# A new static order of all engines in the first batch of a graph layer

### Which function is being tuned?

```python
B, N, F = 8, 2048, 128
h = jnp.maximum(_layernorm(x, axis=-1), 0.0)      # x: (8, 2048, 128)
HW = jnp.einsum('bnf,fo->bno', h, W)              # W: (128, 128)
A_norm = jax.nn.relu((A + A.T) * 0.5)             # A = adj: (2048, 2048), one for all batches
D = jnp.sum(A_norm, axis=1)
D_safe = jnp.where(D > 0, D, 1.0)
d_inv_sqrt = jnp.where(D > 0, D_safe ** (-0.5), 0.0)
L_norm = eye - d_inv_sqrt[:, None] * A_norm * d_inv_sqrt[None, :]
out = x + relu(jnp.einsum('nm,bmo->bno', L_norm, HW))
```

### What does the change do?

Only the order of the calls in the lists of TensorE, GpSimd, VectorE and ScalarE in the first part changes, and where the fillers stand and how many they are. The DMA queue's list, the functions and the batches 1 to 7 stay. Fillers: before W40 W20 W32 W6 W6 V8 V8 V7 V2, 129 in all; after W40 V22 V37 V2 V5 V5 V3 V5 V5, 124 in all. The step M0.0 now stands before T1.0, M0.1 before P0.0, P0.3 before T2.0, and P1.0 to P1.2 before T3.0; M1.0 and M1.1 stand behind T3.0. VectorE takes the statistics of the normalization (`statistics_0`) of block 0 behind four sums instead of one, those of blocks 1 to 3 earlier, and `statistics_1` (of batch 1) later. The diff, cut:

```diff
--- before.py
+++ after.py
@@ -245,15 +245,15 @@
             return 2 if k + 1 < NB else 1
 
         PE_ORDER = (
-            "W40 T0.0 T0.1 W20 T0.2 T0.3 T0.4 W32 T1.0 W6 T1.1 W6 P0.0 T1.2 P0.1 T1.3 P0.2 C0 M0.0 M0.1 "
-            "V8 T2.0 M1.0 T2.1 P0.3 T2.2 T2.3 V8 C1 M1.1 V7 T3.0 V2 M2.0 T3.1 P1.0 P1.1 T3.2 T3.3 P1.2 "
-            "C2 P1.3 M2.1 P2.0 T4.0 P2.1 T4.1 P2.2 P2.3 T4.2 C3 M3.0 T5.0 P3.0 P3.1 T5.1 M3.1 P3.2 T5.2 "
-            "C4 P3.3 T6.0 M4.0 T6.1 T6.2 P4.0 P4.1 P4.2 T7.0 P4.3 T7.1 C5 T7.2 P5.0 P5.1 P5.2 P5.3 M5.0 "
-            "M6.0 T8.0 C6 T8.1 C7 M7.0 T9.0 T9.1 P6.0 P6.1 P6.2 T10.0 P6.3 T10.1 C8 T11.0 P7.0 P7.1 "
-            "T11.1 P7.2 T12.0 C9 P7.3 M8.0 P8.0 P8.1 T13.0 M8.1 P8.2 C10 T14.0 P8.3 P9.0 P9.1 C11 P9.2 "
-            "M9.0 P9.3 M9.1 C12 P10.0 P10.1 M10.0 P10.2 P10.3 T15.0 C13 M10.1 M11.0 P11.0 P11.1 P11.2 "
-            "M12.0 P11.3 P12.0 P12.1 C14 P12.2 P12.3 M13.0 P13.0 P13.1 M14.0 P13.2 P13.3 P14.0 P14.1 "
-            "P14.2 P14.3 P15.0 P15.1 P15.2 P15.3 "
+            "W40 T0.0 T0.1 V22 T0.2 T0.3 T0.4 V37 M0.0 V2 T1.0 V5 T1.1 V5 T1.2 M0.1 P0.0 P0.1 T1.3 P0.2 "
+            "P0.3 C0 V3 T2.0 V5 T2.1 V5 T2.2 T2.3 P1.0 P1.1 P1.2 C1 T3.0 M1.0 T3.1 P1.3 T3.2 T3.3 P2.0 "
+            "P2.1 M1.1 C2 P2.2 T4.0 M2.0 T4.1 P2.3 M2.1 T4.2 P3.0 P3.1 P3.2 C3 T5.0 P3.3 M3.0 T5.1 M3.1 "
+            "T5.2 C4 M4.0 T6.0 P4.0 T6.1 P4.1 P4.2 T6.2 P4.3 T7.0 C5 T7.1 T7.2 P5.0 P5.1 P5.2 M5.0 P5.3 "
+            "C6 T8.0 T8.1 P6.0 P6.1 P6.2 T9.0 M6.0 M7.0 T9.1 P6.3 T10.0 C7 M8.0 C8 P7.0 P7.1 T10.1 P7.2 "
+            "T11.0 C9 T11.1 P7.3 P8.0 P8.1 P8.2 P8.3 T12.0 T13.0 M8.1 P9.0 P9.1 C10 T14.0 C11 P9.2 M9.0 "
+            "T15.0 P9.3 M9.1 P10.0 P10.1 C12 P10.2 C13 C14 P10.3 M10.0 M10.1 M11.0 M12.0 P11.0 P11.1 "
+            "P11.2 P11.3 P12.0 P12.1 P12.2 P12.3 P13.0 P13.1 P13.2 M13.0 P13.3 M14.0 P14.0 P14.1 P14.2 "
+            "P14.3 P15.0 P15.1 P15.2 P15.3 "
         ).split()
         steps = [(u[0], *(int(n) for n in u[1:].split("."))) for u in PE_ORDER]
 
@@ -482,8 +482,8 @@
             roots(0)
             g_neg0(0)
             variances(1)
+            gains_0(1)
             roots(1)
-            gains_0(1)
             g_neg0(1)
             roots(2)
             g_neg0(2)
@@ -496,31 +496,31 @@
             roots(5)
             g_neg0(5)
...
@@ -717,192 +717,192 @@
                                                ).then_inc(u_lo_done, 1)
 
             sums(0, 0)
+            sums(0, 1)
+            sums(0, 2)
+            sums(0, 3)
             statistics_0(0)
             aggregate_0(0)
-            sums(0, 1)
-            shifts_0(0)
-            sums(0, 2)
-            sums(0, 3)
             sums(0, 4)
             lo_half(0, 1, 8)
             degree(0)
             positive(0)
+            shifts_0(0)
             diagonal(0)
+            lo_half(0, 8, NB)
+            sums(1, 0)
             diagonal_lo(0)
-            sums(1, 0)
             g_lo0(0)
             sums(1, 1)
-            lo_half(0, 8, NB)
             sums(1, 2)
+            statistics_0(1)
+            statistics_0(2)
+            statistics_0(3)
+            aggregate_0(1)
             sums(1, 3)
             lo_half(1, 2, 9)
-            statistics_0(1)
-            statistics_0(2)
             add_colsums(0)
             degree(1)
-            statistics_0(3)
             positive(1)
-            aggregate_0(1)
+            shifts_0(1)
             diagonal(1)
             sums(2, 0)
+            diagonal_lo(1)
             sums(2, 1)
+            g_lo0(1)
             lo_half(1, 9, NB)
-            diagonal_lo(1)
-            shifts_0(1)
             sums(2, 2)
             sums(2, 3)
+            lo_half(2, 3, 10)
             add_colsums(1)
-            lo_half(2, 3, 10)
             degree(2)
             positive(2)
-            g_lo0(1)
             sums(3, 0)
+            diagonal(2)
             sums(3, 1)
+            diagonal_lo(2)
+            g_lo0(2)
             lo_half(2, 10, NB)
-            diagonal(2)
-            statistics_0(4)
             sums(3, 2)
...
-            diagonal_lo(12)
+            g_lo0(11)
             positive(14)
-            aggregate_1()
-            diagonal(14)
             add_colsums(14)
             degree(15)
+            positive(15)
+            statistics_1(0)
+            g_lo0(12)
+            statistics_1(1)
+            g_lo0(13)
+            aggregate_1()
             diagonal_lo(13)
-            g_lo0(13)
+            diagonal(14)
+            diagonal(15)
             w_lo()
-            positive(15)
-            diagonal(15)
+            g_lo0(14)
             diagonal_lo(14)
-            g_lo0(14)
+            g_lo0(15)
+            diagonal_lo(15)
             shifts_1()
-            diagonal_lo(15)
-            g_lo0(15)
...
@@ -1095,115 +1095,115 @@
             hi_half(0, 1, 8)
             relu_middle_of_0()
             relu_end_of_0()
+            hi_half(0, 8, NB)
+            mirror(0, 0)
             norm_0(0)
             diagonal_hi(0)
             g_hi0(0)
-            hi_half(0, 8, NB)
+            mirror(0, 1)
             relu_first(1)
             hi_half(1, 2, 9)
             relu_rest(1)
-            mirror(0, 0)
             hi_half(1, 9, NB)
-            mirror(0, 1)
-            mirror(1, 0)
+            norm_0(1)
             diagonal_hi(1)
+            g_hi0(1)
+            norm_0(2)
             relu_first(2)
             hi_half(2, 3, 10)
-            norm_0(1)
             relu_rest(2)
-            g_hi0(1)
             hi_half(2, 10, NB)
-            norm_0(2)
-            mirror(1, 1)
-            mirror(2, 0)
-            relu_first(3)
             g_hi0(2)
             diagonal_hi(2)
+            mirror(1, 0)
+            relu_first(3)
             hi_half(3, 4, 11)
             relu_rest(3)
             norm_0(3)
             hi_half(3, 11, NB)
+            mirror(1, 1)
             g_hi0(3)
+            mirror(2, 0)
             diagonal_hi(3)
-            mirror(2, 1)
             relu_first(4)
             hi_half(4, 5, 12)
             relu_rest(4)
...
```

More of the change, by code:

```diff
@@ L498, in _ @@
             roots(6)
+            g_neg0(6)
             variances(3)
-            g_neg0(6)
             gains_0(3)
             roots(7)
+            g_neg0(7)
             roots(8)
-            g_neg0(7)
             g_neg0(8)
             roots(9)
+            roots(10)
             g_neg0(9)
-            roots(10)
+            roots(11)
             g_neg0(10)
-            roots(11)
             variances(4)
@@ L514, in _ @@
             roots(12)
+            roots(13)
             g_neg0(12)
-            roots(13)
             roots(14)
+            g_neg0(13)
+            g_neg0(14)
+            roots(15)
+            scales()
             variances_1()
-            g_neg0(13)
             roots_1()
-            roots(15)
-            g_neg0(14)
-            scales()
             gains_1()
@@ L729, in _ @@
             positive(0)
+            shifts_0(0)
             diagonal(0)
+            lo_half(0, 8, NB)
+            sums(1, 0)
             diagonal_lo(0)
-            sums(1, 0)
             g_lo0(0)
             sums(1, 1)
-            lo_half(0, 8, NB)
             sums(1, 2)
+            statistics_0(1)
+            statistics_0(2)
+            statistics_0(3)
+            aggregate_0(1)
             sums(1, 3)
             lo_half(1, 2, 9)
-            statistics_0(1)
-            statistics_0(2)
             add_colsums(0)
             degree(1)
-            statistics_0(3)
             positive(1)
-            aggregate_0(1)
+            shifts_0(1)
             diagonal(1)
             sums(2, 0)
+            diagonal_lo(1)
             sums(2, 1)
+            g_lo0(1)
             lo_half(1, 9, NB)
-            diagonal_lo(1)
-            shifts_0(1)
             sums(2, 2)
             sums(2, 3)
+            lo_half(2, 3, 10)
             add_colsums(1)
-            lo_half(2, 3, 10)
             degree(2)
             positive(2)
-            g_lo0(1)
             sums(3, 0)
+            diagonal(2)
             sums(3, 1)
+            diagonal_lo(2)
+            g_lo0(2)
             lo_half(2, 10, NB)
-            diagonal(2)
-            statistics_0(4)
             sums(3, 2)
             sums(3, 3)
+            statistics_0(4)
             statistics_0(5)
-            diagonal_lo(2)
-            g_lo0(2)
+            lo_half(3, 4, 11)
             add_colsums(2)
-            lo_half(3, 4, 11)
             degree(3)
@@ L773, in _ @@
             positive(3)
+            statistics_0(7)
+            diagonal(3)
             sums(4, 0)
-            diagonal(3)
-            statistics_0(7)
             sums(4, 1)
-            lo_half(3, 11, NB)
+            g_lo0(3)
             diagonal_lo(3)
             aggregate_0(2)
-            g_lo0(3)
+            lo_half(3, 11, NB)
             sums(4, 2)
             lo_half(4, 5, 12)
-            sums(5, 0)
-            shifts_0(2)
             add_colsums(3)
             degree(4)
```

(150 more changed lines are left out.)

### What does the profiler show before the change?

How to read it: one execution, slowest core, us unless ns; L and a number is a source line. 1 busy time by engine, 2 the same in 40 slices (tenths; PEclk the granted TensorE clock), 3 DMA queues, 4 the chain that set the end, 5 groups by cost and what they waited for, 6 DMA issues and landing times.

```text
span 401.5 us, 7011 instructions
## 1 busy us (share of the span) xinstructions
PE 394.0 (98%) x2601; PEld 212.6 (53%) x2601; DVE 162.1 (40%) x569; ACT 137.1 (34%) x328; POOL 108.7 (27%) x122
## 2 busy tenths in 40 slices
PE   7899999999999999999999999999999999999996
PEld 7776676545444444444444444444444444444454
DVE  1899999732057004610165004700363005600002
ACT  1898998587113110311113111301122111311121
POOL 1022246535044200451045102431045104420011
PEclk9999999999999999999999999999999999999999
DMA  8999999911500150014001130014001210010001
GB/s 246 338 324 342 338 246 211 202 23 55 157 0 28 52 132 0 28 53 128 5 16 38 48 109 0 26 52 131 0 26 52 80 52 0 28 52 28 26 26 54
DMA packets 66938, 37.64 MB, mean 94 GB/s; under 512 B 16481, under 2 KB 65121, under 8 KB 66913
## 3 DMA queue, kind: packets, MB, share of 16 engines
q1 hardware_dynamic: 66912, 37.30, 34.6%
HBM read 25.23 MB, written 8.39 MB: 84 GB/s over the span
## 4 chain that ended last, share of the span: by engine, by line
PE 95%; DMA 1%; DVE 1%; ACT 1%; SPq 0%; issue 0%; DVEq 0%
PE acc L1319 27%; PE acc L1320 27%; PE acc L1321 27%; PE tp L1289 3%; PE acc L1435 3%; PE tp L1302 2%; PE tp L1328 2%; PE tp L1327 2%; PE tp L1326 2%; PE tp L1312 1%; DMA x<-in_x_dram 1%; ACT stage L1003 1%; DVE stage L584 0%; DVE mat L644 0%; ACT mat L1077 0%
## 5 line engine op out<-in xcount | busy, mean ns | idle before, releaser
L1319 PE MATMUL acc<-mat,g 128*128 128x512 f16 x496 | 188.0, 379 | 0.2 <-DVE g L672 0.2
L1321 PE MATMUL acc<-mat,g 128*128 128x512 f16 x496 | 188.0, 379 | 0.0
L1320 PE MATMUL acc<-mat,g 128*128 128x512 f16 x496 | 188.0, 379 | 0.0
L715 DVE SCALAR_TENSOR_TENSOR stage<-stage,acc 128x512 f16<-128x512 f16 x31 | 21.2, 684 | 182.3 <-ACT stage L1091 182.3
L1321 PEld LDWEIGHTS acc<-mat,g 128*128 128x128 f16 x496 | 48.5, 98 | 58.5
L1224 ACT ACTIVATE stage<-tp,y_out 128x128 f32<-128x128 f32 x124 | 35.4, 369 | 119.8 <-PE tp L1328 117.3
L1319 PEld LDWEIGHTS acc<-mat,g 128*128 128x128 f16 x496 | 48.5, 98 | 52.1 <-issue 0.5
L1320 PEld LDWEIGHTS acc<-mat,g 128*128 128x128 f16 x496 | 48.5, 98 | 51.1
L1091 ACT ACTIVATE stage<-acc 128x512 f16<-128x512 f32 x31 | 18.5, 597 | 103.8 <-PE acc L1321 103.8
L534 POOL TENSOR_TENSOR stage<-stage 128x512 f32<-128x512 f32 x15 | 18.9, 1263 | 50.2 <-ACT stage L1224 50.2
L540 POOL TENSOR_SCALAR veps<-mv 128x16 f32<-128x16 f32 x6 | 1.6, 260 | 112.4 <-DVE mv L922 112.4
(11 more groups left out here) (84 smaller groups left out, 354.1 us busy)
## 6 DMA issues: line engine op xcount, KB each, us to landing
out_dram<-stage SPq DMA_DIRECT2D x31, 256.0 KB, 2.3
stage<-in_x_dram SPq DMA_DIRECT2D x8, 512.0 KB, 5.1
mat<-in_adj_dram SPq DMA_DIRECT2D x13, 256.0 KB, 7.4
x<-in_x_dram SPq DMA_DIRECT2D x6, 512.0 KB, 4.8
mat<-in_adj_dram SPq DMA_DIRECT2D x11, 192.0 KB, 7.3
stage<-in_adj_dram SPq DMA_DIRECT2D x3, 512.0 KB, 5.8
stage<-in_adj_dram SPq DMA_DIRECT2D x1, 960.0 KB, 7.2
stage<-in_adj_dram SPq DMA_DIRECT2D x1, 896.0 KB, 9.6
```

The lines of the kernel that those rows point to most:

```text
L715: nc.vector.scalar_tensor_tensor(out=u16[:, j % 2, 1], in0=u16[:, j % 2, 0], scalar=U_DOWN, in1=acc[:, j, :], op0=ALU.mult, op1=ALU.subtra ...
L1319: nc.tensor.matmul(acc[:, j, :], g[:, par, m, 0, :], blocks(m, a, b, 0), start=(m == 0), stop=False)
L1320: nc.tensor.matmul(acc[:, j, :], g[:, par, m, 1, :], blocks(m, a, b, 0), start=False, stop=False)
L1321: return nc.tensor.matmul(acc[:, j, :], g[:, par, m, 2, :], blocks(m, a, b, 1), start=False, stop=(m == NB - 1))
```

### What were the times without the change?

| | us |
|---|---|
| time, median of 3 runs (lowest to highest) | 403.61 (402.98 to 403.74) |
| the profiled execution's own time | 403.37 |
| its span in the trace | 401.5 |
| TensorE busy | 394.0 (98%) |
| VectorE busy | 162.1 (40%) |
| ScalarE busy | 137.1 (34%) |
| GpSimd busy | 108.7 (27%) |

### What was predicted before the run?

TensorE was taken as the limit, its time being work, idle time and fillers: 1.3 us saved before and just behind T3.0, some 0.3 us lost at product 1, so 403.6 - 1.0 = 402.6 us, between 401.4 and 404.2.

### Did it help?

New time over old: 1.0016, so close to no change.

| | before | after |
|---|---|---|
| median, us (20 runs each) | 403.22 | 403.85 |
| lowest to highest | 402.65 to 403.77 | 403.50 to 404.67 |
| the profiled execution's own time | 403.37 | 403.59 |
| its span | 401.5 | 401.6 |

The change makes the kernel slower by 0.63 us: ratio 1.0016, 95% interval 1.0009 to 1.0022. Put beside the kernel before once more (10 runs against 29), it took 403.88 against 403.17 us, ratio 1.0017, interval 1.0007 to 1.0027.

A forecast was written before the change was run, and what follows sets the result against it.

The forecast's parts named there:

- how much work moves ahead of T3.0: Before T3.0: P1.0 to P1.2 in, 1.92 us; M1.0 and M1.1 out, 0.77 us; 1.15 us replaces fillers and idle time.
- 0.07 us a filler: TensorE, 25.33 to 25.83 us: price read from seven fillers; two fillers fewer behind T3.0 were to save 0.14 us.
- T3.0 would start when its data lands: TensorE at shell 3: data still lands near 25.8 us, so 1.15 us of real work replaces fillers and idle time.
- lost time taken off ahead of T3.0 stays off: TensorE to the end: idle time and fillers saved before T3.0 shorten the whole time, about 1.0 us net.
- runs back to back to the end: TensorE after its 0.36 us wait at T2.0 (20.91 us): no more standing still, so time is work, idle time and fillers.
- on the path that sets the end: The whole net gain of about 1.0 us counts in the kernel's time: 403.6 - 1.0 = 402.6 us.
- the one for waits on VectorE: Product 1 needs its normalized block, whose statistics may wait in VectorE's list for x: some 0.3 us lost.
- The strongest way to the other side: VectorE's early wait for x isn't made good, TensorE gets 2 to 3 us waits: 405 us; chance of slower 0.16.

The follow-up runs named there:

- the second trace: The changed kernel executed once more with no edit, against the kernel before: 403.88 against 403.17 us, ratio 1.0017.

### Why was the prediction wrong?

**The outcome and its cause.** The kernel became slower by 0.63 us (403.22 to 403.85), where 1.0 us faster was forecast. The new lists give TensorE 1.2 us more finished work by the start of shell 3 (its first transposition step, T3.0, about 25.8 us), but the chain of steps over all four engines that makes a shell ready for its product doesn't come to its end correspondingly sooner: product 4 becomes ready even 0.5 us later. TensorE runs into that pace and stands still ahead of products 2, 3 and 4 (0.68, 0.20 and 0.26 us in one trace, 0.68, 0.36 and 0.26 in another), where the profile listed no wait before. The number that shows it: 1.29 us of work put in ahead of product 2 made the changed kernel only 0.31 us slower, and the same work put into the old kernel at about the same time made it 1.30 us slower.

**Right: how much work moves ahead of T3.0.** The sum had three product steps in and fourteen small transpositions out, 1.15 us, or 1.3 us with two fillers. TensorE's lost time at T3.0 (its start less the real work ahead of it) fell from 15.25 to 13.98 us, 1.27 us, in one trace and by 0.98 us in another. The Trainium skill, page "TensorE: Matmul & The Clock Gate", section "Wait — 56ns, not 53.3ns?", gives 215.7 and 55.6 ns as the steps of warm matmuls of 512 and 128 columns. The traces agree, with 215.8 and 55.8 ns, and so do the forecast's 0.64 us a product step (three matmuls) and 0.055 us a small transposition. Its 0.07 us a filler was read across a hole: seven fillers are 0.39 us, and in the 0.50 us between their start and T3.0's TensorE also waited.

**Wrong: that T3.0 would start when its data lands.** The forecast let real work take the place of fillers and idle time with T3.0 still at about 25.8 us. In the old kernel T3.0 starts 0.09 us behind the landing of its last transfer (25.74 us); in the new one the data is there at 25.29 us and T3.0 starts at 25.73, 0.44 us behind it, because TensorE is still at work. (In all three traces with the old lists the distance is 0.09 us, in the five with the new ones 0.34 to 0.51.) Counted from the first step of shell 2, T2.0, which starts 0.09 us behind its own transfers in both kernels, T3.0 started 4.92 us later in the old kernel (25.83 - 20.91) and 5.32 us later in the new one (25.73 - 20.41). So the work in front of T3.0, three product steps more of it, pushes it back by 0.4 us, and with it what VectorE does for shell 3.

**Wrong, and decisive: that lost time taken off ahead of T3.0 stays off.** This is the step that failed. The forecast read from the old trace that TensorE "runs back to back to the end", took its work for the limit, and so put the whole gain "on the path that sets the end". TensorE was the limit only because it carried a backlog of ready products: in the old order product 1 started 6.6 us behind T2.0 and product 2 10.7 us behind. Whoever shortens that backlog finds the next limit just behind it. The profile's chain of the work that ended last shows it: between 33 and 43 us it is TensorE's work alone in the old kernel, and in the new one it passes through VectorE. VectorE's last results for products 2, 3 and 4, in the old kernel (T2.0 at 20.91 us) and in the new one (T2.0 at 20.41 us):

```profile
31.14 0.34 DVE L672 SCALAR_TENSOR_TENSOR g<-norm,inv,g 128x128 f16<-128x128 f32 x1
...
35.85 0.32 DVE L672 SCALAR_TENSOR_TENSOR g<-norm,inv,g 128x128 f16<-128x128 f32 x1
...
41.63 0.33 DVE L672 SCALAR_TENSOR_TENSOR g<-norm,inv,g 128x128 f16<-128x128 f32 x1
```

```profile
28.68 0.34 DVE L672 SCALAR_TENSOR_TENSOR g<-norm,inv,g 128x128 f16<-128x128 f32 x1
...
34.68 0.28 DVE L665 SCALAR_TENSOR_TENSOR mat<-mat,diag 128x128 f16<-128x128 f16 x1
...
41.69 0.28 DVE L665 SCALAR_TENSOR_TENSOR mat<-mat,diag 128x128 f16<-128x128 f16 x1
```

The ends of these rows, counted from T2.0, are when a product may start:

| us behind T2.0 | old: ready | old: starts | new: ready | new: starts |
|---|---|---|---|---|
| product 2 | 10.57 | 10.68 | 8.61 | 8.72 |
| product 3 | 15.26 | 16.09 | 14.55 | 14.81 |
| product 4 | 21.05 | 21.81 | 21.56 | 21.82 |

In the new lists product 2 is ready 2.0 us sooner, product 3 0.7 us sooner, product 4 0.5 us later. In the old ones products 3 and 4 were ready 0.8 us before TensorE came to them; in the new ones each of the three starts 0.1 to 0.3 us behind its operand. The lists buy early products and pay with the shells behind. With four steps of TensorE's list (P1.3, M1.1, P2.3, T6.1) moved so that ready product steps no longer stand ahead of transpositions, product 4 still became ready at 21.55 us, and the time fell by no more than 0.26 us.

**Where shell 4 loses its 0.5 us.** TensorE's list has a part in it after all. From product 3 to product 4 the chain that ended last runs, in the new kernel, through product 3's first steps and the column sums C3 on TensorE, and only then through VectorE (start, duration, what):

```profile
35.22 0.38 PE acc L1319
...
37.32 0.59 PE tp L1312 x24
38.01 0.18 DVE colacc L594
...
41.77 0.21 DVE mat L665
42.23 0.38 PE acc L1319
```

VectorE needs C3 (L1312) for the degree of row 4. The old list has C3 ahead of product 3, 14.6 us behind T2.0; the new one has it behind P3.0 to P3.2, and product 3 waits for VectorE first, so C3 starts at 16.75 us. VectorE stands still for it for 0.22 us (0.38 in the second trace), a wait that the old kernel doesn't have. The rest is there before: T4.1 starts 12.66 instead of 12.41 us behind T2.0, and VectorE's first lo half of shell 4 0.3 us later. This is read from the traces; no run moved C3 back alone. An estimate from these waits is that at most 0.2 to 0.4 us could come of it.

**The sum as it came out**, from T2.0 to the last product: 1.2 us are won by the work done before T3.0; 0.4 us are lost by the later T3.0 and 1.46 us by more lost time behind it (2.92 instead of 1.46 us). That makes 0.67 us slower. The traces have 62.44 against 63.12 us for this stretch, and the device times differ by 0.63 us. The term that was mis-sized is the one for waits on VectorE: 0.3 us in the forecast, at product 1. Product 1 lost 0.22 us in the first trace, close to the forecast only by luck, since that trace lists no wait for x; the decisive term, the waits ahead of products 2 to 4 and small ones behind them, stood in the sum with nothing. The forecast also started from 403.6 us, the median of three runs; 20 runs have 403.22. That 403.85 us lies inside the stated range of 401.4 to 404.2 says nothing for the mechanism.

**The strongest way to the other side** (405 us) named the right engines and the wrong trigger. It had VectorE stuck on data of x that had not landed; of such waits before 45 us the new kernel's two traces list none and one of 0.2 us, the old kernel's one of 0.4 us. It also took VectorE's busy 9.95 of 10 us for the sign of the danger. Busy shares from 26 to 43 us (length, then TensorE, its weight loads, VectorE, ScalarE, GpSimd), in the old kernel and in the new one:

```profile
26.00:43.00 17.00, 17.00 (x188) 12.21 (x188) 16.49 (x49) 15.02 (x34) 4.04 (x9) 1.00 1.09 334
```

```profile
26.00:43.00 17.00, 15.85 (x188) 11.49 (x187) 15.87 (x49) 14.54 (x31) 4.22 (x8) 1.00 1.09 337
```

In the kernel whose TensorE waits, all three big engines are less busy: they wait for each other in a ring (transposition, sum, relu and halves, column sums, degree, root on GpSimd, scaled features, diagonal block, and a bank of four to free). Leaving out some 1.2 us of VectorE's work before 42 us brought the new kernel only 0.26 us. The Trainium skill, page "Perfetto Trace Analysis", section "Identifying the Most-Contended Engine", takes the occupancy of VectorE for a fair measure of how near it is to its limit, judges TensorE by its weight loads and the arithmetic that it gets done instead, and says to work first on the engine that comes out highest. This case doesn't bear out that relieving such an engine helps: in the old kernel VectorE has 97% of this stretch and TensorE's weight loads 72%, and with the same VectorE work left out the kernel took 403.58 us against 403.08.

**Open.** How the 0.5 us by which shell 4 is late divide between the reordered calls of the four engines was not isolated by a run: the lists of one kernel can't be joined with TensorE's list of the other, since each waits for steps in its own order. Why the old kernel loses 0.5 us when VectorE is relieved is open as well, and so is what makes the last transfer for T2.0 land anywhere from 20.3 to 21.5 us.

### What carries over to other kernels?

An engine without waits is the limit of a stretch only as far as its backlog of ready work goes. Before counting saved idle time as saved time, compare for the next few stages when the operands are ready and when the engine uses them: here that margin was 0.1 us at product 2 and 0.8 us at products 3 and 4, and a gain of 1.3 us could not fit in it. A cheap test for it is to put work of the expected gain's size into the busy engine: as far as it costs nothing, a head start is worth nothing either.

When an early event scatters by as much as the effect, measure from that event: single traces 0.2 us apart showed their 0.7 us only when counted from T2.0.

### What did the runs show of the hardware?

The granted clock stayed at 1.00 from 26 to 43 us in the trace of the changed kernel, that is at 2.4 GHz, although TensorE stood still three times there, for 0.68, 0.20 and 0.26 us, and five fillers were gone in all.

At the very start the steps tell more than the clock column. In the kernel before the first 40 fillers, back to back from 1.79 us on, are on average 106 ns apart, and the later ones 55.8 ns; in the changed one the step falls from 107 to 56 ns near the end of these 40. A step of 106 to 107 ns is the pace of the lower level, 1.2 GHz, though the column has 1.00 for 0 to 6 us in both.

The start of T2.0 lay at 20.41, 20.79, 20.61, 20.96 and 21.30 us with the new lists and at 20.91, 20.84 and 21.55 us with the old ones, each 0.09 to 0.10 us behind the landing of its last transfer. That transfer was issued between 12.56 and 12.79 us in all eight traces, so the scatter is in the 7.8 to 8.7 us that it took to land.
